# One decay multiplication per head over two PSUM banks, and rewritten step tables, in a retention and expert kernel

## The chip, the cores and the metric

The kernel runs on one core of one Trainium2 chip. The metric is the device time of one execution in microseconds (us). The engines are called as the profile calls them: PE (TensorE, matrix products), ACT (ScalarE), DVE (VectorE), POOL (GpSimd) and SP (SyncE, which starts DMAs).

## The reference

64 images become tokens: a class token, 196 patches and 32 text rows, so T = 229 tokens of D = 192 each. Per image the reference computes a retention layer and a layer of experts:

```
x = [cls, patches @ W + b] + pos, then the text rows       (64, 229, 192)
n = layernorm(x)
q, k = xpos(n @ Wq), xpos(n @ Wk)                          6 heads of 128
v = n @ Wv                                                 6 heads of 64
s = (q k^T) * decay_mask[h]          (229 x 229, causal, per head)
y = group_norm(s @ v) * silu(n @ Wg)
x = x + y @ Wo
n2 = layernorm(x)
x = x + shared_expert(n2) + sum over the routed experts of w_e * expert_e(n2)
```

There is no softmax: the scores of a head are multiplied by its decay mask and go straight into the product with v. The experts are gated linear units whose two halves are clipped; the routing picks experts per token out of groups, by sorting scores.

## The kernel before

The 64 images run as 32 pairs. Two images stand side by side, 458 columns. A causal 229 x 229 matrix of one image takes two column blocks, 229 and 101, in all 330 columns of one PSUM bank, so a head of a pair has two halves, one per image (b = 0, 1), in banks 0 and 1 of the tile psA.

Each engine executes a written-out list of step names, the tables TENSOR, SCALAR, VECTOR, GPSIMD and SYNC (from line 171 on). One run through the lists is a turn. A turn has steps of several pairs: the embedding of the next pair, the retention of pair p, the shared expert and the routing of pair p-1, and the routed tiles of the pair before; a step marked `.late` belongs to the pair that the preceding turn worked on. `program()` (line 625) runs turns 0 to 3, a loop over turns 4 to 30 (27 turns), turns 31, 32 and 33, and then a flush of the tiles that are left. Turn 0 has no experts, and the last two no retention. An engine takes its steps strictly in the order of its list; semaphores hold a step until what it needs is there. So the lists decide what is queued behind a waiting step.

The steps that matter here:

- project.n (PE, lines 1480 to 1484 and 1491 to 1495): five matmuls each into bank n % 4 of psA; n below 12 are queries and keys (head n // 2), 12 to 15 the values of four row blocks.
- change.n (ACT, lines 920 and 921), by_sin.n (POOL, line 797), cos.n (DVE, line 1165), sin.n (DVE, line 1172): the rotation of project.n, whose product stays in PSUM until change.n and cos.n have read it. value.n (ACT, line 927) copies project.12+n.
- score.h.b (PE, lines 1583 and 1584) into bank b of psA. It waits for sin.2h+1, for h = 0 for value.b, and for h above 0 for the masked step that empties its bank.
- masked.h.b (DVE, line 1179): 330 columns of psA times the mask, into prob for even heads and into normed for odd ones.
- mix.c.b (PE, line 1600): the product with v for heads 2c and 2c+1 of image b. retained.c (ACT) and gate_in.c (PE) follow; gate_in.0 and gate_in.1 use banks 0 and 1 again.
- up.i, half.i, prod.i (DVE, line 1413), clip_e.i (line 1423), clip_o.i (line 1418), lin.i (line 1429), tanh.i, glu.i (line 1435), g_turn.i (PE, line 1701), g_copy.i (ACT, line 1042), down.i (PE, line 1710), finish.b (DVE, line 1441): the experts. Groups 0 and 1 are the shared expert, 2 to 5 routed tiles. up.i (PE, lines 1500 to 1504) waits for the prod of the group before it.
- pick.k (DVE, lines 1316 to 1378 and 1246 to 1310): 42 small steps of the routing; pick.0 is line 1321, pick.20 line 1364, pick.14 and pick.15 lines 1236 and 1238 with 256 columns. pos (PE, lines 1720 and 1724) stands between pick.19 and pick.20.
- x_in.a (PE, lines 1670 and 1675), x_hi, x_low.a (PE, lines 1533 and 1535), x_lo: routed tiles turned to columns and split into a high and a low half; turn_2, hi_2, low_2, lo_2 are the same for the shared expert's input and turn_1, hi_1, low_1, lo_1 for the retention's. less_hi is the function behind low_1, low_2 and x_low: it subtracts the high half in PSUM through a product with an identity.
- scatter.n (POOL, line 830) and add.j (POOL, line 841): indirect DMAs. rstd_2 (POOL) feeds norm_2 (ACT).

```
def masked(p, h, b):
    n = 2 * h + b
    dve.wait_ge(s_score, nth(2 * H, p, n))
    ...
    nc.vector.tensor_tensor(prob_of(h, b), psA[:, b, 0:SC], mask[:, h, :], ALU.mult).then_inc(s_prob, 1)
```

Of the kernel before, what the change touches and what calls it, by code (L numbers as in the profile page):

```python
# [165 lines left out]
def in_order(table):  # L166
# [5 lines left out]
    project.0  project.1  turn_2.late  project.2  project.3  low_2.late  project.4  project.5  up.0  project.6  # L172
    project.7  up.1  project.8  project.9  project.10  project.11  project.12  project.13  score.0.0  g_turn.0
    score.0.1  score.1.0  x_in.0  score.1.1  project.14  x_low.0  score.2.0  project.15  up.2  mix.0.0  g_turn.1
    score.2.1  mix.0.1  down.0  up.3  score.3.0  score.3.1  mix.1.0  down.1  g_turn.2  score.4.0  mix.1.1  pos
    score.4.1  score.5.0  down.2  score.5.1  gate_in.0  g_turn.3  mix.2.0  mix.2.1  x_in.1  gate_in.1  head_sums
# [1664 lines left out]
```

## Time and profile before

| | us |
|---|---|
| median of three runs | 2632.53 |
| lowest and highest | 2621.45, 2636.01 |
| the profiled execution | 2637.39 |
| its span | 2635.2 |
| PE, DVE, ACT, POOL busy in the span | 2280.0, 1583.6, 1590.3, 1312.4 |

The profiled execution is 4.9 us over the median. The page gives each engine's busy time and its costliest groups of instructions; windows cut the span into stretches; the waits name, for each stretch without work on an engine, what ended it; a timeline lists the instructions of a stretch in order of their starts, with the idle time ahead of one and its releaser in brackets. Names are those of the program's tiles; a line is that of the kernel before. In the tables of windows, a turn is taken from the start of project.0 to the next one's.

### The profile page before, as it was taken

What the parts mean: (1) busy time and instruction counts of PE and PEld (TensorE: products, weight loads), DVE (VectorE), ACT (ScalarE), POOL (GpSimd) and SP (SyncE); (2) the same over time, 40 slices, a digit from 0 to 9 for tenths busy, and PEclk for the clock granted to TensorE, in tenths of its full rate; (3) what the DMA queues carried; (4) which work ended last, traced back from release to release, by engine and by line L of the source; (5) the groups of instructions that cost most, each with busy time, mean ns of one, the idle gap of its engine ahead of it and who ended that gap; (6) DMA issues with size and microseconds to landing.
All of it is one profiled execution on the core that took longest, in us unless ns stands there. A gap on an engine that the chain in (4) does not pass through costs nothing. (4 is left out here: it accounts for less than half of the span.)

```text
span 2635.2 us, 50884 instructions
## 1 busy us (share of the span) xinstructions
PE 2280.0 (87%) x12896; PEld 1972.9 (75%) x12896; DVE 1583.6 (60%) x4994; ACT 1590.3 (60%) x3899; POOL 1312.4 (50%) x1155
## 2 busy tenths in 40 slices
PE   2789998989999898998999899998999999987574
PEld 1678787877788787877788788777888777876363
DVE  3556676666676666666666666666666667664221
ACT  3446666666666666666666666666666666664232
POOL 0344556555555555555555555655555555553233
PEclk6899999999999999999999999999999999998566
DMA  5401222222222222222212222222212222221222
GB/s 138 110 28 49 55 51 51 58 57 55 41 48 54 54 51 50 56 57 57 52 36 57 53 52 49 54 58 57 55 38 50 54 54 47 52 40 40 59 45 29
DMA packets 162217, 141.64 MB, mean 54 GB/s; under 512 B 20756, under 2 KB 155349, under 8 KB 162166
## 3 DMA queue, kind: packets, MB, share of 16 engines
q1 hardware_dynamic: 114310, 89.95, 12.7%
q0 software_dynamic: 47856, 51.08, 11.3%
q8 instruction: 23, 0.38, 0.1%
q14 instruction: 28, 0.23, 0.0%
HBM read 78.66 MB, written 66.01 MB: 55 GB/s over the span
## 5 line engine op out<-in xcount | busy, mean ns | idle before, releaser
L797 POOL TENSOR_TENSOR swap<-swap,rot_tab 128x458 f32<-128x458 f32 x384 | 453.4, 1229 | 232.8 <-ACT swap L921 225.5
L830 POOL DMA_INDIRECT slots<-x2row,index x254 | 252.0, 992 | 612.3 <-DVE heads L1378 481.5
L841 POOL DMA_INDIRECT out<-hb,tile_id x217 | 359.7, 1657 | 231.2 <-ACT hb L1049 102.9
L1165 DVE TENSOR_TENSOR qk<-psA,rot_tab 128x458 f32<-128x458 f32 x384 | 242.6, 632 | 214.6 <-ACT swap L921 207.9
L1172 DVE TENSOR_TENSOR qk<-qk,swap 128x458 f32<-128x458 f32 x384 | 275.8, 731 | 63.2 <-POOL swap L797 61.8
L920 ACT ACTIVATE swap<-psA 64x458 f32<-64x458 f32 x384 | 211.3, 550 | 137.4 <-DVE qk L1172 110.0
L1516 PE MATMUL psF<-w_tok,patch 128*128 128x192 f32 (+1 forms) x1536 | 256.3, 327 | 2.6 <-DMA patch<-in_patches 2.6
L1710 PE MATMUL psF<-w,gT 97*128 (+1 forms) x746 | 186.1, 372 | 78.4 <-ACT gT L1042 44.9
L1516 PEld LDWEIGHTS psF<-w_tok,patch 128*128 128x128 f32 (+1 forms) x1536 | 251.3, 177 | 3.0 <-DMA patch<-in_patches 2.9
L1480 PE MATMUL psA<-x1A_hi,wA_hi 128*128 128x458 f32 x480 | 205.6, 428 | 41.0 <-DMA w_o<-in_w_o 30.5
L1028 ACT ACTIVATE hb<-psF 128x384 f32<-128x384 f32 x202 | 94.2, 466 | 232.8 <-PE psF L1504 204.7
L1583 PE MATMUL psA<-qk 128*128 128x229 f32 x768 | 223.7, 373 | 2.6 <-DVE prob L1179 2.6
L921 ACT ACTIVATE swap<-psA 64x458 f32<-64x458 f32 x384 | 209.3, 545 | 9.4
L1710 PEld LDWEIGHTS psF<-w,gT 97*128 97x128 f32 x746 | 125.1, 202 | 116.9 <-issue 109.0
L1413 DVE TENSOR_TENSOR hb<-psF,hb 128x384 f32<-128x384 f32 x202 | 105.5, 522 | 159.5 <-ACT hb L1028 146.6
L1042 ACT ACTIVATE gT<-psF 96x256 f32<-96x256 f32 x202 | 72.3, 358 | 191.3 <-PE psF L1701 190.4
L1483 PE MATMUL psA<-x1B,wB_hi 128*128 128x458 f32 x480 | 184.1, 384 | 0.0
L1481 PE MATMUL psA<-x1A_hi,wA_lo 128*128 128x458 f32 x480 | 184.0, 383 | 0.0
L1482 PE MATMUL psA<-x1A_lo,wA_hi 128*128 128x458 f32 x480 | 182.4, 380 | 0.0
L1584 PEld LDWEIGHTS psA<-qk 128*128 128x128 f32 x768 | 145.7, 190 | 2.7
L1480 PEld LDWEIGHTS psA<-x1A_hi,wA_hi 128*128 128x128 f32 x480 | 94.2, 196 | 70.9 <-DMA w_o<-in_w_o 30.9
L1600 PE MATMUL psA<-prob,val 128*64 128x229 f32 (+1 forms) x768 | 141.4, 313 | 3.6 <-ACT val L927 1.3
(241 smaller groups left out, 6050.0 us busy)
## 6 DMA issues: line engine op xcount, KB each, us to landing
patch<-in_patches SPq DMA_DIRECT2D x32, 1176.0 KB, 6.5
xt<-slots SPq DMA_DIRECT2D x245, 100.5 KB, 2.4
out<-hid SPq DMA_DIRECT2D x64, 96.0 KB
out<-hid SPq DMA_DIRECT2D x64, 75.8 KB
slots<-x2row,index POOLq DMA_INDIRECT x254, 2.5
slots<-in_c_fill SPq DMA_DIRECT2D x36, 100.5 KB, 2.5
out<-hb,tile_id POOLq DMA_INDIRECT x217, 3.6
hid<-in_txt SPq DMA_DIRECT2D x64, 24.0 KB
```

The costliest lines, as they stand in the source:

```text
L797: nc.gpsimd.tensor_tensor(s, s, rot_tab[:, k:k + 1, :].to_broadcast([P, 2, T]), ALU.mult).then_inc(s_sin, 1)
L830: nc.gpsimd.indirect_dma_start(slots, bass.IndirectOffsetOnAxis(ap=index[:, slot, c:c + 1], axis=0), x2row[:, c, :], None).then_inc(s_scat ...
L841: nc.gpsimd.indirect_dma_start(out_rows, bass.IndirectOffsetOnAxis(ap=tokens_of[:, j:j + 1], axis=0), hb[:, buffer_of(p, g), j % 2, :], No ...
L920: nc.scalar.activation(swap[0:64, n % 2, :], bank[64:P, 0:TT], ACT.Copy).then_inc(s_swap, 1)
L921: nc.scalar.activation(swap[64:P, n % 2, :], bank[0:64, 0:TT], ACT.Copy).then_inc(s_swap, 1)
L1165: nc.vector.tensor_tensor(qk[:, n, :].rearrange("p (b t) -> p b t", b=2), psA[:, n % 4, 0:TT].rearrange("p (b t) -> p b t", b=2), rot_tab[ ...
L1172: nc.vector.tensor_tensor(qk[:, n, :], qk[:, n, :], swap[:, n % 2, :], ALU.add).then_inc(s_rot, 1)
L1480: nc.tensor.matmul(out, wA_hi[:, w], x1A_hi[:, :], start=True, stop=False)
L1483: nc.tensor.matmul(out, wB_hi[:, w], x1B[:, :], start=False, stop=False)
L1516: last = nc.tensor.matmul(psF[0:m, 2 + b, k * D:(k + 1) * D], patch[:, 2 * c + b, t0:t0 + m], w_tok[:, c, :], start=(c == 0), stop=(c == P ...
L1583: nc.tensor.matmul(psA[:, b, 0:T], k[:, t0:t0 + P], q[:, t0:t0 + T], start=True, stop=True)
L1710: last = nc.tensor.matmul(psF[:, 3, k * D:(k + 1) * D], gT[:, half_of(p, i), k * P:(k + 1) * P], w_2[:, w], start=True, stop=True)
```

## The change

1. The masked step is one per head: it waits for both halves' scores and multiplies 2 x 330 columns of banks 0 and 1 in one DVE instruction, the mask read twice. The semaphore s_prob counts six a pair rather than twelve. So both scores of head h wait for the whole of masked.h-1, mix.c for masked.2c+1, and gate_in.0 and gate_in.1 for masked.5.
2. In less_hi the second matmul, for the last 64 of the 192 rows, contracts over all 128 rows of a tile (x1B_z, x2B_z or xtZ) with 64 columns of the identity, rather than over 64 rows with 128 columns. The rows of ones in x2B_z are set at the start.
3. The five tables are written anew.

```diff
-            def masked(p, h, b):
-                n = 2 * h + b
-                dve.wait_ge(s_score, nth(2 * H, p, n))
+            def masked(p, h):
+
+                dve.wait_ge(s_score, nth(2 * H, p, 2 * h + 1))
                 if h > 1 or later(p):
-                    dve.wait_ge(s_pv, nth(H, p, 2 * (h // 2 - 1) + b))
-                nc.vector.tensor_tensor(prob_of(h, b), psA[:, b, 0:SC], mask[:, h, :], ALU.mult).then_inc(s_prob, 1)
+                    dve.wait_ge(s_pv, nth(H, p, 2 * (h // 2 - 1) + 1))
+                nc.vector.tensor_tensor(probs_of(h), psA[:, 0:2, 0:SC], mask[:, h:h + 1, :].to_broadcast([P, 2, SC]),
+                                        ALU.mult).then_inc(s_prob, 1)
...
                 pe.wait_ge(s_hi, done + copies)
-                nc.tensor.matmul(bankB, ident[0:DB, :], xB, start=False, stop=True, skip_group_check=True).then_inc(s_low, 1)
+                nc.tensor.matmul(bankB[0:DB, :], ident[:, rows], xB, start=False, stop=True, skip_group_check=True).then_inc(s_low, 1)
...
-                    pe.wait_ge(s_prob, nth(2 * H, p, 2 * h - 2 + b))
+                    pe.wait_ge(s_prob, nth(H, p, h - 1))
...
-                pe.wait_ge(s_prob, nth(2 * H, p, 4 * c + 2 + b))
+                pe.wait_ge(s_prob, nth(H, p, 2 * c + 1))
...
-                    pe.wait_ge(s_prob, nth(2 * H, p, 2 * H - 2 + c))
+                    pe.wait_ge(s_prob, nth(H, p, H - 1))
```

The middle of the new TENSOR table and the part of VECTOR that belongs to it:

```
TENSOR  ... project.10  up.1  project.11  project.12  project.13  g_turn.0  score.0.0
    score.0.1  x_in.0  score.1.0  project.14  project.15  score.1.1  x_low.0  score.2.0  mix.0.0  up.2  down.0
    score.2.1  mix.0.1  g_turn.1  score.3.0  up.3  score.3.1  down.1  mix.1.0  score.4.0  g_turn.2  score.4.1  mix.1.1
    pos  score.5.0  down.2  score.5.1  gate_in.0  mix.2.0  mix.2.1  g_turn.3  gate_in.1  x_in.1  gate_in.2 ...
VECTOR  ... prod.1  pick.0  sin.9  pick.1  cos.10  cos.11  masked.0 ... prod.2  finish.0  pick.14  clip_e.2  pick.15  masked.2
    ... finish.1  clip_o.3  pick.20  masked.4 ...
```

In SCALAR, scaled.5.late stands ahead of change.0, g_copy.0 ahead of change.10 and change.11. In GPSIMD, scatter.4 to scatter.7 and add.2 go into the next turn, ahead of rstd_2. In SYNC, load stands behind fetch.0 and the stores behind fetch.5.

DVE, from prod.1 to the first masked steps (L1165 and L1170 are cos, L1172 and L1177 sin, L1179 and L1184 masked; an L1161 or L1166 row is a wait). Before:

```order
L1179 TENSOR_TENSOR prob<-psA,mask 128x330
L1316 REGISTER_ALU
L1334 RECIPROCAL few<-few 128x4
L1161 ISA
L1165 TENSOR_TENSOR qk<-psA,rot_tab 128x458
L1179 TENSOR_TENSOR prob<-psA,mask 128x330
L1316 REGISTER_ALU
L1336 TENSOR_TENSOR lg<-lg,few 128x32
L1423 TENSOR_SCALAR hb<-hb 128x2x96
L1161 ISA
L1165 TENSOR_TENSOR qk<-psA,rot_tab 128x458
L1179 TENSOR_TENSOR normed<-psA,mask 128x330
```

and with the change, from the end of prod.1 on:

```order
L1419 TENSOR_TENSOR hb<-psF,hb 128x384
L1322 REGISTER_ALU
L1326 ISA
L1327 TENSOR_SCALAR x2row<-x2row 128x4
L1177 TENSOR_TENSOR qk<-qk,swap 128x458
L1322 REGISTER_ALU
L1332 TENSOR_REDUCE few<-lg 128x4
L1166 ISA
L1170 TENSOR_TENSOR qk<-psA,rot_tab 128x458
L1166 ISA
L1170 TENSOR_TENSOR qk<-psA,rot_tab 128x458
L1184 TENSOR_TENSOR prob<-psA,mask 128x660
```

Masked.0.0 and masked.0.1 stood ahead of the last two cos steps, between them and behind; now the one masked step of head 0 stands behind both, and pick.0 (L1327) stands just ahead of them.

DVE around pos, whose product L1364 (L1370 with the change) reads. Before:

```order
L1441 TENSOR_TENSOR hid<-psF,hid 128x384
L1178 REGISTER_ALU
L1179 TENSOR_TENSOR prob<-psA,mask 128x330
L1316 REGISTER_ALU
L1364 TENSOR_TENSOR place<-psF,heads 128x32
L1423 TENSOR_SCALAR hb<-hb 128x2x96
L1316 REGISTER_ALU
L1367 TENSOR_TENSOR place<-place,member 128x32
L1178 REGISTER_ALU
L1179 TENSOR_TENSOR prob<-psA,mask 128x330
```

and with the change:

```order
L1447 TENSOR_TENSOR hid<-psF,hid 128x384
L1429 TENSOR_SCALAR hb<-hb 128x2x96
L1322 REGISTER_ALU
L1370 TENSOR_TENSOR place<-psF,heads 128x32
L1183 REGISTER_ALU
L1184 TENSOR_TENSOR prob<-psA,mask 128x660
```

The first half of head 4 stood ahead of pick.20 and the second three steps behind it; now the whole of head 4 stands directly behind pick.20.

PE from score.0.1 on (L1583 and L1584, with the change L1590 and L1591, are a score's two matmuls; the ones over ident and xt are x_in.0). Before:

```order
L1583 MATMUL psA<-qk 128x229
L1584 MATMUL psA<-qk 128x101
L1583 MATMUL psA<-qk 128x229
L1584 MATMUL psA<-qk 128x101
L1660 ISA
L1662 TENSOR_LOAD tile_e
L1662 ISA x2
L1669 ISA
L1670 MATMUL psF<-ident,xt 128x128 x3
L1669 REGISTER_ALU
L1670 MATMUL psF<-ident,xt 128x128
L1675 MATMUL psF<-ident,xt 64x128 x4
```

and with the change:

```order
L1590 MATMUL psA<-qk 128x229
L1591 MATMUL psA<-qk 128x101
L1667 ISA
L1669 TENSOR_LOAD tile_e
L1669 ISA x2
L1676 ISA
L1677 MATMUL psF<-ident,xt 128x128 x3
L1676 REGISTER_ALU
L1677 MATMUL psF<-ident,xt 128x128
L1682 MATMUL psF<-ident,xt 64x128 x4
L1587 REGISTER_ALU
L1590 MATMUL psA<-qk 128x229
```

Score.1.0 stood between score.0.1 and x_in.0 and stands behind x_in.0 now.

## Rows read from the trace of the kernel before

**Rows 1.** The page, part 1: busy us (share of the span) xinstructions of each engine

```profile
PE 2280.0 (87%) x12896; PEld 1972.9 (75%) x12896; DVE 1583.6 (60%) x4994; ACT 1590.3 (60%) x3899; POOL 1312.4 (50%) x1155
```

**Rows 2.** Windows: us, then busy us (xinstructions) by engine, clock, DMA share, GB/s; loop, one turn

```profile
348.99:2342.21 1993.22, 1831.41 (x10692) 1593.89 (x10692) 1298.85 (x4131) 1298.32 (x3213) 1075.01 (x944) 0.99 0.23 52
...
1161.38:1235.54 74.16, 68.29 (x396) 59.41 (x396) 48.57 (x153) 48.09 (x119) 40.00 (x36) 0.98 0.23 52
```

**Rows 3.** Waits of PE in that turn: us in total, times, longest us

```profile
PE psF L1500 <- DVE hb L1413: 1.7, 1, 1.7
...
PE psF L1670 <- ACT gT L1042: 0.7, 1, 0.7
```

**Rows 4.** Line 1321 (pick.0) in the loop: duration ns min/median/max

```profile
L1321 DVE TENSOR_SCALAR x2row<-x2row x27: 867/3129/3155, 360.5 to 2281.5; 128x4 int32<-128x4 int32 x27
```

**Rows 5.** DVE's groups by line and form in the loop: xcount | busy us, mean ns | idle

```profile
L1165 DVE TENSOR_TENSOR qk<-psA,rot_tab 128x458 f32<-128x458 f32 x324 | 204.7, 632 | 177.1 <-ACT swap L921 175.9
L1179 DVE TENSOR_TENSOR normed<-psA,mask 128x330 f32<-128x330 f32 x162 | 80.0, 494 | 16.3 <-PE psA L1584 16.3
...
L1238 DVE TENSOR_TENSOR cmp<-cmp,tie_e 128x256 f32<-128x256 f32 x27 | 11.5, 425 | 0.9
```

**Rows 6.** Timeline of PE in that turn: start us, us, line, operation [idle before]

```profile
1185.67 0.55 PE L1583 MATMUL psA<-qk 128*128 128x229 f32 x2
...
1188.37 0.65 PE L1670 MATMUL psF<-ident,xt 128*128 128x128 f32 x4 [0.35 <-issue]
...
1189.29 0.55 PE L1583 MATMUL psA<-qk 128*128 128x229 f32 x2
...
1190.77 0.39 PE L1533 MATMUL psF<-x,ident 128*128 128x512 f32 x1
...
1191.52 0.65 PE L1583 MATMUL psA<-qk 128*128 128x229 f32 x2
...
1195.66 0.42 PE L1701 MATMUL psF<-ident,hb 128*96 128x128 f32 x2
...
1197.32 0.92 PE L1710 MATMUL psF<-w,gT 97*128 97x192 f32 x4
1197.94 0.47 PE L1500 MATMUL psF<-wA_hi,x 128*128 x1
...
1201.27 0.38 PE L1600 MATMUL psA<-prob,val 128*64 128x229 f32 x1
...
1204.35 0.19 PE L1720 MATMUL psF<-member,strict 128*128 128x40 bf16 x1
...
1204.49 0.63 PE L1583 MATMUL psA<-qk 128*128 128x229 f32 x2
...
1205.16 0.58 PE L1583 MATMUL psA<-qk 128*128 128x229 f32 x2
```

**Rows 7.** Timeline of DVE in that turn

```profile
1198.27 0.56 DVE L1441 TENSOR_TENSOR hid<-psF,hid 128x384 f32<-128x384 f32 x1 [1.47 <-PE psF L1710]
1198.75 0.90 DVE L1179 TENSOR_TENSOR prob<-psA,mask 128x330 f32<-128x330 f32 x2
...
1200.62 0.50 DVE L1179 TENSOR_TENSOR normed<-psA,mask 128x330 f32<-128x330 f32 x1 [0.61 <-PE psA L1584]
...
1204.74 0.19 DVE L1364 TENSOR_TENSOR place<-psF,heads 128x32 f32<-128x32 f32 x1 [0.41 <-PE psF L1724]
...
1205.45 0.50 DVE L1179 TENSOR_TENSOR prob<-psA,mask 128x330 f32<-128x330 f32 x1 [0.25 <-PE psA L1584]
```

**Rows 8.** Timeline of ACT in that turn: value.1 and the second copy of change.11

```profile
1185.87 0.49 ACT L927 ACTIVATE val<-psA 128x384 f32<-128x384 f32 x1 [0.65 <-PE psA L1495]
...
1188.51 0.55 ACT L921 ACTIVATE swap<-psA 64x458 f32<-64x458 f32 x1
```

**Rows 9.** The page, part 5: scatter (L830) on POOL

```profile
L830 POOL DMA_INDIRECT slots<-x2row,index x254 | 252.0, 992 | 612.3 <-DVE heads L1378 481.5
```

**Rows 10.** Windows around a turn's start at 1088.32 us

```profile
1087.38:1090.79 3.41, 3.30 (x9) 2.68 (x10) 0.00 (x0) 2.79 (x7) 1.43 (x3) 0.50 0.64 119
```

More of the change, by code:

```diff
@@ L171 @@
 TENSOR = in_order("""
[L172 to L176, printed above, removed]
@@ L179 @@
+    pos  score.5.0  down.2  score.5.1  gate_in.0  mix.2.0  mix.2.1  g_turn.3  gate_in.1  x_in.1  gate_in.2  x_low.1
+    head_sums  embed.0  up.4  embed.1  g_turn.4  up.5  attn_out.0  attn_out.1  down.3  turn_1  down.4  g_turn.5  low_1
+    down.5
 """)
 SCALAR = in_order("""
-    lo_1.late  norm_2.late  change.0  scaled.5.late  change.1  hi_2.late  change.2  change.3  lo_2.late  change.4
-    change.5  half.0  logits.0  change.6  change.7  logits.1  half.1  change.8  change.9  tanh.0  exp  value.0
@@ L185 @@
-    value.1  change.10  g_copy.0  change.11  x_hi.0  x_lo.0  tanh.1  value.2  value.3  half.2  g_copy.1  retained.0
-    half.3  tanh.2  g_copy.2  retained.1  tanh.3  scaled.2  copy  g_copy.3  retained.2  x_hi.1  x_lo.1  half.4
-    scale_a.0  gate_tanh.0  gate_tanh.1  scale_b.0  scale_b.1  scale_a.1  tanh.4  scale_b.2  scale_a.2  gate_tanh.2
+    lo_1.late  norm_2.late  scaled.5.late  change.0  change.1  hi_2.late  change.2  change.3  lo_2.late  change.4
+    change.5  half.0  logits.0  change.6  change.7  change.8  change.9  tanh.0  half.1  logits.1  value.0  value.1
@@ L188 @@
+    g_copy.0  change.10  change.11  x_hi.0  value.2  exp  value.3  x_lo.0  tanh.1  half.2  g_copy.1  retained.0
+    half.3  tanh.2  g_copy.2  scaled.2  tanh.3  retained.1  gate_tanh.0  g_copy.3  retained.2  x_hi.1  x_lo.1  copy
+    scale_b.0  scale_a.0  scale_a.1  gate_tanh.1  scale_b.1  scale_a.2  half.4  gate_tanh.2  tanh.4  scale_b.2
     g_copy.4  half.5  norm_1  tanh.5  scaled.3  hi_1  scaled.4  g_copy.5
@@ L209 @@
[L209 removed]
+    cos.0  cos.1  sin.0  pick.37.late  sin.1  cos.2  pick.38.late  cos.3  sin.2  pick.39.late  sin.3  pick.40.late
+    cos.4  cos.5  prod.0  sin.4  pick.41.late  sin.5  pick.42.late  clip_o.0  cos.6  cos.7  sin.6  clip_e.0  sin.7
+    lin.0  cos.8  cos.9  glu.0  pick.43.late  sin.8  prod.1  pick.0  sin.9  pick.1  cos.10  cos.11
+    masked.0  pick.2  sin.10  pick.3  clip_o.1  pick.4  fate.0  pick.5  masked.1  pick.6
+    clip_e.1  pick.7  lin.1  pick.8  pick.9  glu.1  pick.11  pick.12  pick.13  prod.2  finish.0  pick.14  clip_e.2
```

53 lines of the change are left out of this document (26 added, 27 removed).

## The prediction

> **What bounds the kernel now.** I read the page first: TensorE (PE) is busy for 2280.0 us of 2635.2 (87%) [rows 1]. The windows show that the loop, turns 4 to 30, is 27 turns in 1993.22 us, so 73.8 us a turn, with PE busy for 1831.41 us of it (92%), DVE and ACT for 65%, at a mean granted clock of 0.99 [rows 2]. So a turn is PE's work plus its gaps, and the change is worth the gaps that it closes and opens. I therefore took one turn apart (1161.38 to 1235.54, 74.16 us). Its PE waits are short; the longest, 1.7 us, is for prod.0 (L1413), which up.1 needs [rows 3]. It comes from pick.0 (L1321), an instruction on 128x4 numbers that stands ahead of prod.0 on DVE and takes 3.1 us in most turns (median 3129 ns), 0.87 us at the least [rows 4].
>
> The rest of PE's row is closed because the twelve masked steps are halves. A score writes bank 0 or 1 of psA; while DVE multiplies one half, PE computes the other, and the next head's first score asks only for the first half. The merged step takes this overlap away: it starts when both scores are done, and both scores of the next head wait for it.
>
> **The merged instruction's price.** No DVE instruction of 660 columns from PSUM is in the trace. Two rows give the slope: 458 columns take 632 ns and 330 take 494 [rows 5], 1.08 ns a column, so 0.85 us for 660. The bounds are 0.71 us (660 columns by the slope alone, with no fixed part) and 0.99 (two of today's). I take 0.85, since the operation and the kinds of source are those of the two rows. A step behind another on DVE starts about 0.08 us before the end shown for that one (L1441 of 1198.27 lasts 0.56, and the next starts at 1198.75 [rows 7]), so DVE saves some 12 x 0.42 - 6 x 0.77 = 0.4 us a turn; but DVE is idle for a third of it.
>
> **The round trip.** Score.4.1 begins at 1204.49 and score.5.0 at 1205.16 [rows 6], a slot of 0.67 us; its masked starts at 1205.45 [rows 7], 0.29 after PE's slot ended. Back from DVE, masked.3.0 ends at 1200.62 + 0.50 [rows 7] and mix.1.0, which waits for it, starts at 1201.27 [rows 6], 0.15 later. With 0.85 between, a head's round trip is 1.29 us, and what PE has to do in it decides. I follow the new tables through the turn, each step beside the turn read:
>
> 1. **Up to score.0.0: -1.7.** Up.0 waits for the last copy of lo_2 on ACT. The new order puts scaled.5 ahead of change.0, but up to lo_2 ACT's list holds the same steps, so up.0 doesn't move. Up.1 now stands behind project.10 and pick.0 behind prod.1: the wait of 1.7 us goes, and score.0.0's place comes at 1183.95 instead of 1185.67 [rows 6]. Pick.0 can hold up sin.9 and cos.10 instead, by up to its 3.1 us; I take nothing for that, and keep it for the upper end.
> 2. **Masked.0: +2.0.** It now stands behind cos.10 and cos.11, which need change.10 and change.11 on ACT, behind value.1 and g_copy.0. From the start of value.1 (1185.87) to the end of change.11 (1188.51 + 0.55) is 3.19 us today [rows 8], with the same work in it. Value.1 comes 1.72 earlier, so change.11 ends at 1187.34. Cos.11 (0.55, its 632 ns less the overlap), masked.0 (0.85) and 0.15 give 1188.9 for score.1.0. Until then PE has g_turn.0, score.0.0, score.0.1 and x_in.0 (1188.37 to 1189.29, 0.92 [rows 6]) and is through at about 1186.4: a wait of 2.5 us. Score.1.0's slot ends at 1189.6; today the same steps are done at 1189.29, where score.1.1 starts. So the lead of 1.7 is spent and 0.3 more.
> 3. **Masked.1: +0.5.** Between score.1.1 and score.2.0 stands x_low.0, 0.75 us (1190.77 to 1191.52 [rows 6]): 1.29 - 0.75.
> 4. **Masked.2: +1.0.** After down.0, DVE has finish.0, pick.14, clip_e.2, pick.15 and masked.2 in that order. Finish.0 starts at 1198.27, 0.33 after down.0's slot (1197.32 to 1197.94) [rows 6, 7]. It takes 0.48 to the next start, two comparisons 0.34 each (425 ns [rows 5] less the overlap), the clip 0.2 (an estimate between them and L1364's 0.19), masked.2 0.85, and 0.15: 2.7 us after down.0. PE has score.2.1, mix.0.1 and g_turn.1, which stand side by side today from 1195.66 to 1197.32, 1.66 us [rows 6].
> 5. **Masked.3: +0.5.** Ahead of mix.1.0 stands down.1, 0.62: a wait of 0.67, where some 0.2 is today.
> 6. **Masked.4: +1.4.** It is queued behind pick.20 (L1364), which waits for pos. Pos starts at 1204.35 and L1364 at 1204.74 [rows 6, 7]; 0.11, 0.85 and 0.15 later is 1.5 after pos starts, and pos holds PE for 0.14.
> 7. **Masked.5: +1.3.** Gate_in.0 follows score.5.1 at once and waits for the whole round trip. Today it asks for masked.5.0, done by then.
> 8. **Gate_in.0 to up.4: -0.3.** Today x_in.1 waits 0.7 for ACT's gT [rows 3]; the new order has mix.2.0 and mix.2.1 ahead of g_turn.3, and gate_in.1 ahead of x_in.1. I give back half.
> 9. **Low halves: -0.1.** Four matmuls a turn contract 128 rows instead of 64. Next to the 128-row neighbour, whose slot is half of x_low's 0.75 or a little less, each may gain about 0.1 us; an engine wait stands behind each. Between 0 and -0.4.
> 10. **Scatter.4 to 7 and add.2 in the next turn, SP's new places: 0.** Rstd_2 on POOL comes behind them, but what it feeds on ACT is queued behind lo_1, and POOL is idle for half of the span [rows 1]. If this cover is gone, four scatters of 0.99 us [rows 9] stand before up.0: 4 us a turn more.
>
> The sum is -1.7 + 2.0 + 0.5 + 1.0 + 0.5 + 1.4 + 1.3 - 0.3 - 0.1 = 4.6 us a turn. The mean turn is 0.3 us shorter than the one read, which would add 0.3; I leave that out against DVE and ACT catching up during the first waits. 27 turns make 124 us. The four written-out turns that have attention and experts get half, 9 us: +133 us. The profiled execution took 2637.39 us (span 2635.2) and would become 2770; the median of the runs, 2632.53, lies 4.9 lower: **2766 us**. With the bounds of the merged instruction, six waits of 0.14 less or more are 0.84 us a turn: 2743 to 2789.
>
> **The clock.** From 1087.38 to 1090.79 the granted clock was 0.50, the lower of the two levels, 1.2 GHz [rows 10], at the start of a turn, after the thinner end of the one before. At half the clock the 3.41 us do the work of 1.7. The loop's mean of 0.99 [rows 2] says that such stretches are few. The new gaps lie in mid-turn. The Trainium skill ("TensorE: Matmul & The Clock Gate", A second HAM failure mode: psum-queue depth-cycling) says that short idle times between groups of matmuls that cycle through PSUM banks can make the clock go back and forth, which speaks against this change; this trace shows its drop at a turn's start, behind a stretch with many gaps, and agrees so far. By that rule the fourth rival's time would come out.
>
> **The rivals.**
> - *The lead stays (faster).* If every masked step is covered, the 1.7 us at up.1 remain. The point that decides is whether masked.0 is done when x_in.0 is (1186.4 in step 2, against 1188.75). For it: the wait is real and its cause is moved away. Against: change.11, cos.11 and 0.85 us lie between. 27 turns of 1.7, a third of it off for turns with a short pick.0, are -31 us, and with all of step 9 -42: about 2595 us.
> - *Nothing to be measured.* DVE's 0.4 us a turn are won and the waits just eat the lead: 31 x 0.4 = 12 us, 2620 us, about the 0.5% that a measurement of this kernel can tell from no change. The Trainium skill ("VectorE: DVE Perf Modes", Rules for kernel authors) tells whoever chains DVE work to minimise the number of instructions. By that rule this case would hold. The rows have DVE busy for 65%, so what one step delays weighs more here than their number.
> - *Half of the waits.* Other engines run ahead while PE waits, and later waits shrink, as that of 0.7 for gT may [rows 3]: 2.3 us a turn, +66 us, 2699 us.
> - *The clock falls in mid-turn too.* Half a stretch to one stretch of 1.7 us a turn is 23 to 46 us more: 2789 to 2812 us.
>
> That the merged instruction is made as two, or takes as long, lies inside the bounds: 2789 us.
>
> **How the numbers follow.** The forecast (2735 to 2790) has 0.52, half of the waits 0.2, the clock 0.14, the lead that stays 0.09, nothing to be measured 0.05. The range leaves out the last two and a little above the clock's case, and takes in half of the upper doubts of steps 1 and 10: 2665 to 2825 us. Faster by over 0.5% has 0.09, within it 0.05, slower 0.86.
>
> **What would show it.** Right: the loop's turn is 78 to 79 us; PE waits for the masked line before score.1.0 (some 2.5 us), score.2.0, score.3.0, mix.1.0, score.5.0 and gate_in.0; up.1 no longer waits for prod.0; DVE has six 128x660 instructions a turn of about 0.85 us; PE's busy time stays near 2280 us. Wrong: no PE wait for masked above 0.3 us, or a turn below 74 us. If masked takes over 1 us, or the loop's mean clock falls below 0.97, the size is off for these reasons.

## The result and the profile after

The changed kernel takes 2887.2 us (median of four runs, 2883.56 to 2891.8) against 2632.59 for the kernel before: 1.0972 times as long, interval 1.0948 to 1.0997. That is 254.6 us more where 133 were forecast, outside the range. The sign was right, the size about half of it.

The page's first part, and the windows of the loop (27 turns), of one turn and of three stretches within it (columns as in [rows 2]):

```profile
PE 2315.6 (80%) x12896; PEld 1989.1 (69%) x12896; DVE 1608.1 (56%) x4802; ACT 1586.1 (55%) x3899; POOL 1301.0 (45%) x1155
```

```profile
376.02:2587.49 2211.47, 1867.58 (x10693) 1610.17 (x10693) 1320.66 (x3969) 1294.42 (x3214) 1065.16 (x945) 0.98 0.21 47
1195.41:1277.23 81.82, 69.38 (x397) 59.87 (x397) 48.73 (x147) 47.95 (x120) 39.27 (x35) 0.97 0.21 47
1219.50:1224.70 5.20, 2.57 (x19) 2.22 (x18) 4.34 (x12) 4.47 (x9) 2.34 (x3) 1.00 0.00 0
1224.70:1226.40 1.70, 1.69 (x7) 1.68 (x8) 0.60 (x2) 0.25 (x1) 0.00 (x0) 0.65 0.00 0
1226.40:1228.10 1.70, 1.70 (x7) 1.70 (x6) 0.00 (x0) 0.61 (x2) 0.00 (x0) 0.50 0.00 0
```

A turn takes 2211.47 / 27 = 81.9 us instead of 73.8. Two things are to be seen. PE's busy time rose by 35.6 us with the same number of matmuls. And the clock of the turn's middle is not full: after a stretch in which PE was busy for 2.57 of 5.20 us, it fell to 0.50, the 1.2 GHz level. Over the loop the granted clock stood at the lower level for 98.6 us, against 47.8 in the kernel before, where the drops came at the start of about every second turn.

The waits of PE over the whole execution (us in total, times, longest):

```profile
PE psA L1590 <- DVE prob L1184: 137.7, 96, 3.2
...
PE psF L1506 <- ACT x2B L1011: 46.2, 32, 1.8
PE psA L1486 <- DVE qk L1170: 34.6, 33, 1.8
...
PE psA L1486 <- DVE normed L1184: 30.0, 32, 0.9
PE psF L1708 <- DVE hb L1441: 28.2, 31, 7.0
PE psA L1497 <- DVE qk L1170: 26.2, 29, 2.4
...
PE psA L1590 <- DVE normed L1184: 21.3, 32, 1.0
...
PE psA L1607 <- DVE normed L1184: 9.5, 32, 1.0
```

Four of these lines wait for the masked line L1184 (prob or normed): 137.7 + 30.0 + 21.3 + 9.5 = 198.5 us, 6.2 us in each of 32 turns with attention. Before, the same stood at 2.6 us; its lines that matter:

```profile
PE psF L1500 <- DVE hb L1413: 31.8, 19, 1.7
...
PE psF L1526 <- ACT hb L1049: 27.0, 30, 2.9
...
PE psF L1670 <- ACT gT L1042: 22.0, 35, 0.7
...
PE psA L1491 <- DVE qk L1165: 13.1, 32, 1.6
...
PE psA L1583 <- DVE prob L1179: 2.6, 3, 1.2
```

So of the idle time, 196 us came with the masked step: the merge and its new places in the lists together, which the first experiment takes apart. The waits for qk (a cos step) at a projection rose from 14.7 (the line above and one of 1.6) to 60.8, the one for x2B (lo_2 on ACT) at up.0 from 5.7 to 46.2, the one for glu's hb (L1441) at g_turn from 9.9 in 4 waits to 28.2 in 31, mostly at g_turn.0. In return, the waits at up.1 (31.8), at turn_2 (27.0) and at x_in.1 (22.0) went down to 3.4, 1.2 and 4.9.

The merged instruction, for even heads (durations ns min/median/max; for odd heads the median is 846):

```profile
L1184 DVE TENSOR_TENSOR prob<-psA,mask x96: 833/841/846, 96.5 to 2637.0; 128x660 f32<-128x660 f32 x96
```

It takes 0.84 us where 0.85 was taken. Pick.0 (L1327 now) takes 0.16 us (median 157 ns) instead of 3.1. One turn, from 1195.41, at the places of [rows 6]:

```profile
1205.00 0.45 PE L1506 MATMUL psF<-wA_hi,x2A_hi 128*128 128x392 f32 x1 [1.75 <-ACT x2B L1011]
...
1212.34 0.45 PE L1486 MATMUL psA<-x1A_hi,wA_hi 128*128 128x458 f32 x1 [1.08 <-DVE qk L1170]
...
1217.33 0.41 PE L1497 MATMUL psA<-wA_hi,x1A_hi 128*128 128x384 f32 x1 [0.86 <-DVE qk L1170]
...
1220.31 0.55 PE L1590 MATMUL psA<-qk 128*128 128x229 f32 x2
...
1224.71 0.69 PE L1590 MATMUL psA<-qk 128*128 128x229 f32 x2 [2.16 <-DVE prob L1184]
...
1225.48 0.67 PE L1497 MATMUL psA<-wA_hi,x1A_hi 128*128 128x384 f32 x1
...
1227.23 0.52 PE L1497 MATMUL psA<-wA_hi,x1A_hi 128*128 128x384 f32 x1
...
1230.42 0.66 PE L1590 MATMUL psA<-qk 128*128 128x229 f32 x2 [0.45 <-DVE normed L1184]
...
1237.18 0.65 PE L1590 MATMUL psA<-qk 128*128 128x229 f32 x2 [0.93 <-DVE prob L1184]
...
1241.34 0.41 PE L1607 MATMUL psA<-prob,val 128*64 128x229 f32 x1 [0.26 <-DVE normed L1184]
...
1245.77 0.66 PE L1590 MATMUL psA<-qk 128*128 128x229 f32 x2 [1.13 <-DVE prob L1184]
...
1248.82 0.48 PE L1486 MATMUL psA<-x1A_hi,wA_hi 128*128 128x458 f32 x1 [0.94 <-DVE normed L1184]
```

and two rows of the kernel before that answer to it, the second matmul of x_low.0 and gate_in.0:

```profile
1191.09 0.50 PE L1535 MATMUL psF<-x,ident 64*128 64x512 f32 x1
...
1207.00 0.48 PE L1480 MATMUL psA<-x1A_hi,wA_hi 128*128 128x458 f32 x1
```

From the turn's start to each place, before and after, with the same work done up to it (work that comes later in the kernel before is added there: at score.0.0 g_turn.0's 0.21 us, at score.2.0 project.15's 0.95, at mix.1.0 down.1's 0.62; score.3.0's place is there up.3's start, score.1.0's end the start of score.1.1):

| place | before | after | later by | forecast |
|---|---|---|---|---|
| score.0.0 | 24.50 | 24.90 | 0.4 | -1.7 |
| score.1.0 done | 27.91 | 30.07 | 2.2 | 0.3 |
| score.2.0 | 31.09 | 35.01 | 3.9 | 0.8 |
| score.3.0 | 36.56 | 41.77 | 5.2 | 1.8 |
| mix.1.0 | 40.51 | 45.93 | 5.4 | 2.3 |
| score.5.0 | 43.78 | 50.36 | 6.6 | 3.7 |
| gate_in.0 | 45.62 | 53.41 | 7.8 | 5.0 |
| end of the turn | 74.16 | 81.82 | 7.7 | 4.6 |

From score.2.0 on, the rows go down nearly as the forecast does (3.8 more against 3.8). The miss lies above: 2.1 us by score.0.0, and another 1.2 between score.1.0 and score.2.0.

### The profile page after: what moved, and what is told of

It reads as the page before. It is cut to its first block and busy times, and to the rows that moved or that the text cites. A ratio compares the mean times of both kernels' runs of the same rounds, so it can differ in the third digit from the quotient of the medians.

```text
span 2885.7 us, 50610 instructions
## 1 busy us (share of the span) xinstructions
PE 2315.6 (80%) x12896; PEld 1989.1 (69%) x12896; DVE 1608.1 (56%) x4802; ACT 1586.1 (55%) x3899; POOL 1301.0 (45%) x1155
## 5 line engine op out<-in xcount | busy, mean ns | idle before, releaser
L801 POOL TENSOR_TENSOR swap<-swap,rot_tab 128x458 f32<-128x458 f32 x384 | 467.4, 1373 | 206.8 <-ACT swap L925 202.2
L1170 DVE TENSOR_TENSOR qk<-psA,rot_tab 128x458 f32<-128x458 f32 x384 | 243.8, 635 | 358.4 <-ACT swap L925 353.4
L845 POOL DMA_INDIRECT out<-hb,tile_id x217 | 362.9, 1672 | 170.9 <-issue 91.2
L1590 PE MATMUL psA<-qk 128*128 128x229 f32 x768 | 235.7, 390 | 159.0 <-DVE prob L1184 137.7
L1177 DVE TENSOR_TENSOR qk<-qk,swap 128x458 f32<-128x458 f32 x384 | 317.2, 828 | 17.5 <-POOL swap L801 17.5
L924 ACT ACTIVATE swap<-psA 64x458 f32<-64x458 f32 x384 | 211.4, 550 | 189.1 <-DVE qk L1177 168.6
L1486 PE MATMUL psA<-x1A_hi,wA_hi 128*128 128x458 f32 x480 | 203.2, 423 | 102.4 <-DVE qk L1170 34.6
L1522 PE MATMUL psF<-w_tok,patch 128*128 128x192 f32 (+1 forms) x1536 | 264.8, 330 | 2.8 <-DMA patch<-in_patches 2.5
L1590 PEld LDWEIGHTS psA<-qk 128*128 128x128 f32 x768 | 125.6, 194 | 197.2 <-DVE prob L1184 130.4
L1591 PEld LDWEIGHTS psA<-qk 128*128 128x128 f32 x768 | 151.5, 197 | 3.9
```

What stands on the lines that cost most here:

```text
L801: nc.gpsimd.tensor_tensor(s, s, rot_tab[:, k:k + 1, :].to_broadcast([P, 2, T]), ALU.mult).then_inc(s_sin, 1)
L845: nc.gpsimd.indirect_dma_start(out_rows, bass.IndirectOffsetOnAxis(ap=tokens_of[:, j:j + 1], axis=0), hb[:, buffer_of(p, g), j % 2, :], No ...
L924: nc.scalar.activation(swap[0:64, n % 2, :], bank[64:P, 0:TT], ACT.Copy).then_inc(s_swap, 1)
L1170: nc.vector.tensor_tensor(qk[:, n, :].rearrange("p (b t) -> p b t", b=2), psA[:, n % 4, 0:TT].rearrange("p (b t) -> p b t", b=2), rot_tab[ ...
L1177: nc.vector.tensor_tensor(qk[:, n, :], qk[:, n, :], swap[:, n % 2, :], ALU.add).then_inc(s_rot, 1)
L1486: nc.tensor.matmul(out, wA_hi[:, w], x1A_hi[:, :], start=True, stop=False)
```

## The experiments

Times are medians; each group of up to four kernels ran beside the kernel before on the same chip (2628 to 2635 us). The changed kernel ran in a group of its own, so a difference from its 2887.2 us is uncertain by some 5 us. Theory A was: the merged step's round trips, a slower rotation chain and a drop of the clock share the loss.

**The masked step cut into halves again**, in the new lists.

```diff
-    masked.0  pick.2  sin.10 ...
+    masked.0.0  masked.0.1  pick.2  sin.10 ...
```

> The changed kernel with the masked step cut into its two halves again (twelve of 330 columns, both halves where the one step stood in the list, a head's scores and mix asking for one half as before); new lists and new low halves stay. Theory A (the merged step's round trips, the clock drop behind the first of them, and a slower rotation chain share the loss): the waits for the masked step were 198 us in all; the halves save about 0.4 us at heads 0, 2 and 4, where DVE's queue sets the time, 0.5 at heads 1 and 3 and 1.1 at head 5, 3.4 us a turn, and up to 1.0 more if the clock stays up: 2750 to 2785 us. Rival B (the rewritten lists cost nearly all of it by themselves): 2850 us or more. Rival C (the merge costs all of it): 2640 us or less.

Measured: 2781.06 us (ratio 1.0575). 106 us of the loss are the merge as it stands in these lists; some 150 us remain with the halves, and this although the low halves, which save some 15 us by themselves (below), are in it; so the lists have a price of their own. The expectation held. PE's waits for the masked line are still there:

```profile
PE psA L1589 <- DVE prob L1184: 110.2, 94, 2.9
...
PE psA L1589 <- DVE normed L1184: 12.8, 24, 0.6
```

These are 123 us, of 198.5 with the merged step. So the greater part of the waits for the masked step comes from its new place in the lists, and about 75 us from the merge. Before score.1.0 PE still waits 1.91 us (median) with halves, 2.16 with the merged step.

**The merge alone**, in the lists before.

```diff
-    masked.1.0 ... masked.1.1  pick.11 ...
+    ... masked.1  pick.11 ...
```

> The kernel before with the merged masked step alone, at the place of the second half in the list before; low halves and all other lists as before. Theory A: six waits of about 1.1 to 1.3 us (1.0 at mix.1.0 more than now) where PE has no other work between, and none where it has (heads 1 and 2): 3.5 to 4.9 us a turn, 2740 to 2785 us, and no slower rotation chain, so score.0.0 stays where it was. Rival B (lists): within 20 us of the kernel before. Rival C: 2850 us or more.

Measured: 2802.88 us (1.0649), 175 us more, past the upper end by 18. Its waits of PE for the masked step:

```profile
PE psA L1586 <- DVE prob L1181: 90.1, 66, 1.8
...
PE psA L1603 <- DVE normed L1181: 43.0, 32, 1.5
...
PE psA L1483 <- DVE normed L1181: 30.0, 32, 0.9
```

163 us, at the four places where PE has next to nothing else to do (heads 0 and 4 in the first line). The last two lines, mix.1.0 and gate_in.0, are 1.3 and 0.9 us a time, near the round trip of 1.29 and below it. At heads 1 and 2, with 1.7 and 3.2 us of other work between, there is no wait. That is the rule of the prediction's round trip, on another order. The merge costs 175 us in the old lists and 106 in the new ones. That is not because the new ones cover it: there PE waits 123 us for the masked step with halves already, and the merge adds to waits that exist. With the merged step, the new lists, low halves included, are 84 us slower than the old ones.

**Score.1.0 behind project.14 and project.15.**

```diff
-    score.0.1  x_in.0  score.1.0  project.14  project.15  score.1.1
+    score.0.1  x_in.0  project.14  project.15  score.1.0  score.1.1
```

> The changed kernel with score.1.0 moved behind project.14 and project.15 on PE. Theory A with the clock: the wait of 2.2 us before score.1.0 is filled by the two projections, which run at the full clock again (0.95 us each instead of 1.75 and 1.2 to the next start): 2.5 to 3 us a turn less, 2795 to 2810 us, and no stretch at a granted clock of 0.5 in mid-turn. If the clock plays no part (the gap is filled, but the projections' length has another cause): 1.9 us a turn, 2825 us, project.14 still 1.5 us or longer. If another wait (masked.1) takes it all: 2870 us or more.

Measured: 2813.35 us (1.0695), 74 us less than the change, 3 us past the expected band. Project.14 and project.15 take 1.15 and 0.96 us to the next start, and in the turn looked at the clock of the middle was 1.00; but project.0 and project.1 at a turn's start became slower (1.38 and 1.91 us to the next start, medians, instead of 1.15 and 1.06), so a part of what was won in the middle went back there.

**POOL's list of before** in the changed kernel.

```diff
-    scatter.4.late ... add.2.late  by_sin.0  by_sin.1  add.3.late  by_sin.2  by_sin.3  add.4.late  by_sin.4  by_sin.5
-    add.5.late  by_sin.6  by_sin.7  add.6.late  by_sin.8 ...
+    rstd_2.late  add.3.late  by_sin.0  by_sin.1  by_sin.2  by_sin.3  add.4.late  by_sin.4  by_sin.5  add.5.late
+    by_sin.6  by_sin.7  by_sin.8  by_sin.9  add.6.late ...
```

> The changed kernel with POOL's list of before (adds 4 and 5 behind by_sin.3 and by_sin.5, add.6 behind by_sin.9, scatters 4 to 7 and add.2 in their own turn). Theory D (the rotation chain is slow because POOL waits for an add's landing ahead of by_sin.6 and by_sin.8): the waits for qk at project.10 and project.12 (1.1 and 0.9 us a turn) go or fall below 0.5, score.0.0 starts 1 to 2.6 us earlier, 2805 to 2855 us. Rival E (up.1's new place and DVE's list alone set it): 2875 us or more, the two waits as they are.

Measured: 2839.0 us (1.0795), 48 us less. Of the two waits for qk, the one at project.10 fell from 34.6 to 9.6 us, the one at project.12 nearly stayed (26.2 to 23.2). Theory D held for the first, and score.0.0 started 1.6 us earlier (median of twenty turns).

**Masked.0 ahead of cos.10 and cos.11.**

```diff
-    cos.10  cos.11  masked.0
+    masked.0  cos.10  cos.11
```

> The changed kernel with masked.0 ahead of cos.10 and cos.11 on DVE. Theory A: it then waits only for score.0.1, starts some 2 us earlier, so PE's wait of 2.2 us before score.1.0 falls to 0.2 to 0.5, the clock stays up there, and project.14 and project.15 take 0.95 us each: 2.5 to 3.2 us a turn less, 2790 to 2810 us. If the two cos steps, now 0.8 us later, hold up project.14 instead: 2830 to 2860 us. If masked.0 isn't set by its place: 2880 us or more.

Measured: 2814.35 us (1.0688), 73 us less, 4 us past the slow end of the first case. The wait before score.1.0 fell from 2.2 to 0.2 us, so masked.0's place did set it. About 0.8 us came back before score.2.0, whose wait for masked.1 grew from 0.65 to 1.42 (medians).

**Masked.2 and masked.4 ahead of the steps that queued before them.**

```diff
-    prod.2  finish.0  pick.14  clip_e.2  pick.15  masked.2
+    prod.2  masked.2  finish.0  pick.14  clip_e.2  pick.15
...
-    pick.20  masked.4
+    masked.4  pick.20
```

> The changed kernel with masked.2 ahead of finish.0, pick.14, clip_e.2 and pick.15, and masked.4 ahead of pick.20. Theory A (the steps queued ahead of them set these two waits): the wait before score.3.0 (1.1 us) goes, as mix.0.1, g_turn.1 and their 1.6 us cover a round trip of 1.29; the one before score.5.0 (1.27) falls to about 0.45, as mix.1.1 and pos cover 0.85: 1.9 us a turn less, 2820 to 2835 us. If the round trip itself is what these waits are, or the steps put behind them are missed elsewhere: 2865 us or more.

Measured: 2885.46 us (1.0949), nothing won. The theory's account of these two waits fell by half: they went from 1.1 and 1.3 us (medians, counted from the end of PE's slot before; the rows' idle time is 0.15 less) to 0.76 and 0.87, not to 0 and 0.45. What is left has a reason in the code: masked.2 overwrites prob, so it waits for mix.0.1, and masked.4 for mix.1.1; with halves, each half waits for its own mix. The trace bears it out, with two waits of DVE for a mix (L1606) in each of 32 turns, where the changed kernel has two in all:

```profile
DVE prob L1183 <- PE psA L1606: 72.4, 64, 3.3
```

Only 0.26 and 0.14 us of PE's work lie between these and the next score. A second prob buffer, to prove what it would win, was not tried. And the 0.7 us that were won there didn't shorten the turn. The loop:

```profile
376.89:2586.00 2209.11, 1900.92 (x10692) 1639.36 (x10692) 1326.99 (x3969) 1295.64 (x3213) 1066.18 (x945) 0.96 0.21 47
```

The loop's clock is 0.96 instead of 0.98, and PE's busy time in it 1900.92 us instead of 1867.58. In one turn the clock is at 0.54 in its start (1194.37 to 1197.77) as well as at 0.65 in its middle (1224.37 to 1227.77); project.0 to project.1 takes 1.95 us (median), where the changed kernel takes 1.15. Why it falls twice here isn't settled.

**Pick.0 behind sin.5 in the kernel before**, nothing else.

```diff
-    cos.4  pick.0  cos.5  prod.0  sin.4  clip_e.0  sin.5  clip_o.0
+    cos.4  cos.5  prod.0  sin.4  clip_e.0  sin.5  pick.0  clip_o.0
```

> The kernel before with pick.0 behind sin.5 instead of between cos.4 and cos.5, nothing else. Theory: its 3.1 us are DVE standing until POOL's two by_sin are done; behind sin.5 those are done, so it takes 0.2 to 0.9 us, no turn has the wait of 1.7 us at up.1, all turns are of the 73.1 us kind: 17 turns of 1.1 us, about 2608 us. If the stall moves with it, or the next step takes it over: 2620 us or more.

Measured: 2637.71 us (1.0012, interval 0.9999 to 1.0024): nothing won. Pick.0 takes 0.46 us, up.1 starts at 13.9 us of its turn instead of 15.8, and then project.12 waits for a cos step: 37.9 us in all instead of 13.1. Score.0.0 starts 0.6 us earlier, not 1.7. So the lead of step 1 isn't there in the old lists either.

**The low halves alone**, in the kernel before.

```diff
-                nc.tensor.matmul(bankB, ident[0:DB, :], xB, ...)
+                nc.tensor.matmul(bankB[0:DB, :], ident[:, rows], xB, ...)
```

> The kernel before with the low halves alone changed (128 rows against 64 columns of the identity, rows of ones set at the start). Theory A: 0 to 0.1 us for each of four a turn, each with an engine's wait behind it, so within 12 us of the kernel before. If the 128-row form costs: 2640 us or more; if it gains all it can, 0.4 us a turn: 2616 us.

Measured: 2618.69 us (0.9942, interval 0.9926 to 0.9958): 15 us, 0.5 us a turn, past the upper bound of step 9 (0.4) instead of its 0.1. It is faster than both kernels, by 0.6% against the one before. x_low.0 there, two matmuls and the score behind them:

```profile
1178.13 0.39 PE L1535 MATMUL psF<-x,ident 128*128 128x512 f32 x1
1178.36 0.40 PE L1537 MATMUL psF<-x,ident 128*64 128x512 f32 x1
1178.59 0.55 PE L1585 MATMUL psA<-qk 128*128 128x229 f32 x2
```

The slots are 0.23 us each. Before, the second one was 0.43 (1191.09 to 1191.52), and the one ahead of it 0.32 [rows 6]. The Trainium skill (TensorE: Matmul & The Clock Gate, LDWEIGHTS) says that loading weights takes time by their columns and not by the rows contracted. The loads on record agree (medians: 183 ns for 64 rows with 128 columns, 188 for 128 with 128, 133 for 128 rows with 64 columns). The loads differ by 0.05 us only, the slots by 0.20, and the neighbour with 128 rows and 128 columns has a slot of 0.23 too. The rest goes with the 64 rows: behind that product the next load, the score's, starts only at 1191.52, as the slot ends, and in this run at 1178.36, together with the product. Why is not shown.

**A third buffer for the rotation's swapped halves**, in the changed kernel and in the one with the low halves alone.

```diff
+        def swap_of(n, rows=slice(0, P)):
+            if n % 3 == 2 and n < 11:
+                return third[rows, :]
+            return swap[rows, 0 if n == 11 else n % 3, :]
...
-                    act.wait_ge(s_rot, nth(2 * H, p, n - 2))
+                first = {0: -1, 1: -2, 2: -1, 11: 9}.get(n, n - 3)
+                    act.wait_ge(s_rot, nth(2 * H, p, first))
```

> The changed kernel with a third buffer for the rotation's swapped halves (change.2, 5 and 8 write into prob, idle at that time), so that change.n waits for sin.n-3 instead of sin.n-2. Theory F (the rotation's ring of two buffers paces project.10 to 13): the waits for qk at project.10 and project.12, 60 us in all, go, score.0.0 starts 1.5 to 2.6 us earlier, 2805 to 2840 us. Rival G (POOL's adds, standing between the by_sin steps, pace it whatever the buffers): 2870 us or more, ACT's waits for sin moved to DVE's waits for by_sin.

Measured: 2890.67 us (1.0981). Theory F fell: ACT's waits for sin went from 168.6 to 119.5 us, and DVE waits 60.1 us for by_sin instead of 17.5.

> The kernel before with the 128-row low halves and the third swap buffer. Theory F: the 1.7 us wait at up.1 hangs on pick.0 and stays in the long turns, so little is won: 2600 to 2619 us. If the ring sets more of the turn than that: below 2595 us.

Measured: 2686.94 us (1.0207), slower than the kernel before and than the low halves alone, with 63.3 us of waits for a cos step at project.12 to 15 instead of 13.1. Why a buffer more makes it slower isn't settled.

And with pick.0 moved as well:

```diff
-    cos.4  pick.0  cos.5 ... sin.5  clip_o.0
+    cos.4  cos.5 ... sin.5  pick.0  clip_o.0
```

> The kernel before with the 128-row low halves, the third swap buffer and pick.0 behind sin.5. Theory F: with pick.0 out of the way and the ring widened the lead of step 1 appears, score.0.0 at 22.5 to 23 us after the start of a turn, and it isn't lost behind halves: 2585 to 2600 us, faster than both kernels. If the chain is paced by something else, score.0.0 stays at 23.7: 2612 us or more.

Measured: 2629.13 us (0.9989, interval 0.9974 to 1.0004). Up.1 starts at 13.8 us of the turn, and score.0.0 at 25.5 (medians): later than before. Pick.0 was not out of the way: it takes some 3.2 us in 17 of 31 turns here, where it stands behind sin.5, and project.12 waits 51.3 us in all. So the run doesn't test the lead with both obstacles gone; it shows only that up.1's earlier start doesn't bring score.0.0 forward.

**POOL's list and the values first, both at once.**

```diff
-    score.0.1  x_in.0  score.1.0  project.14  project.15  score.1.1
+    score.0.1  x_in.0  project.14  project.15  score.1.0  score.1.1
...
-    add.5.late  by_sin.6  by_sin.7  add.6.late  by_sin.8  by_sin.9
+    add.5.late  by_sin.6  by_sin.7  by_sin.8  by_sin.9  add.6.late
```

> The changed kernel with POOL's list of before and score.1.0 behind project.14 and project.15 on PE, both at once. If the two losses are separate they add, 74 and 48 us less: 2765 us. If the clock falls at a turn's start instead (as it began to with values first), 20 to 40 us of it come back: 2785 to 2805 us.

Measured: 2780.29 us (1.056): 107 us less, where the two alone sum to 122. They are mostly separate losses, with some 15 us given back, between the two cases.

**No adds.** This leaves the routed experts' rows out of the output, and with them the adds' transfers.

```diff
-                nc.gpsimd.indirect_dma_start(out_rows, ..., compute_op=ALU.add).then_inc(s_add, 16)
+                pool.sem_inc(s_add, 16)
```

> The changed kernel without its adds: POOL counts each add as landed and issues no DMA, so the routed experts' rows are left out of the output. Theory G (POOL's adds, each waiting for the landing of the one before, hold up the by_sin steps and, through the buffers of hb, the half steps on ACT ahead of the change steps, and so set when project.10 and project.12 may start): the two waits for qk, 60 us in all, fall below 15, score.0.0 starts 1.6 to 2.6 us earlier: 2800 to 2840 us. Rival H (the order of DVE and ACT alone): waits as they are, 2870 us or more.

Measured: 2759.54 us (1.0495), 128 us less, more than expected. Its waits at the projections:

```profile
PE psA L1484 <- DVE qk L1168: 9.1, 28, 1.6
...
PE psA L1495 <- DVE qk L1168: 1.6, 1, 1.6
```

The two waits for qk are 10.7 us in all (60.8 with adds), and score.0.0 starts at 22.8 us of its turn: the prediction's step 1 had 22.6.

The same edit in the kernel before:

> The kernel before without its adds in the same way. Theory G: here the adds cost less, as the wait at up.1 for pick.0 comes first and stays or falls (POOL starts its by_sin steps earlier): 2600 to 2630 us. If the adds pace both kernels alike: 2580 us or less.

Measured: 2574.3 us (0.9761), 60 us less than with adds, inside the second case. Pick.0 takes 0.61 us, up.1 no longer waits, and score.0.0 starts at 22.3 us of its turn instead of 24.3: without adds a lead like step 1's is there. So the adds cost the kernel before 60 us and the changed one 128, the flush's adds in both; in the loop alone they cost 38 (1993.2 to 1955.1) and 88 (2211.5 to 2123.2). The difference, 50 us or 1.9 a turn, is what the loop of the changed kernel also wins with POOL's list of before (2211.5 to 2161.0). Without adds the change costs 185 us.

**Up.1 back behind project.7** in the changed kernel.

```diff
-    project.7  project.8  project.9  project.10  up.1  project.11
+    project.7  up.1  project.8  project.9  project.10  project.11
```

> The changed kernel with up.1 back behind project.7 on PE. Theory G: PE's order there isn't what sets score.0.0, the chain of change, by_sin, sin and cos is: up.1 is done while PE would wait at project.10, score.0.0 moves by less than 0.5 us, 2875 to 2890 us. Rival I (up.1 gave project.10 its cover, and 1.2 us are lost by its move): 2840 to 2860 us.

Measured: 2883.73 us (1.0947). Project.10 has no wait now, project.12 has one of 2 us, and score.0.0 starts at 25.7 us of the turn, no earlier: up.1's place is not the cause.

## Why the prediction missed, by its own steps

**Steps 1 and 10 failed.** Step 1 let the wait of 1.7 us at up.1 turn into a lead at score.0.0; step 10 put POOL's new list at nothing, and it costs some 50 us. Step 1 was right that up.0 doesn't move (9.6 us after the turn's start, 9.9 before; its new wait is PE being through with the steps ahead of it earlier) and that the wait at up.1 goes. But in the turn read the 1.7 us come back behind it, as 1.08 at project.10, 0.86 at project.12 (0.18 before) and 0.48 at g_turn.0, which waits for glu.0. POOL in the turn of above:

```profile
1202.75 2.33 POOL L801 TENSOR_TENSOR swap<-swap,rot_tab 128x458 f32<-128x458 f32 x2
...
1207.17 2.69 POOL L801 TENSOR_TENSOR swap<-swap,rot_tab 128x458 f32<-128x458 f32 x2
1211.13 1.57 POOL L845 DMA_INDIRECT out<-hb,tile_id  x1 [1.26 <-DMA out<-hb,tile_id]
1212.15 2.70 POOL L801 TENSOR_TENSOR swap<-swap,rot_tab 128x458 f32<-128x458 f32 x2
1215.97 1.57 POOL L845 DMA_INDIRECT out<-hb,tile_id  x1 [1.12 <-DMA out<-hb,tile_id]
1217.00 2.70 POOL L801 TENSOR_TENSOR swap<-swap,rot_tab 128x458 f32<-128x458 f32 x2
```

The by_sin pairs (L801) start 4.4, 5.0 and 4.8 us after one another. Ahead of each stands an add (L845), and the ones of 1211.13 and 1215.97 waited 1.26 and 1.12 us, until the add before had landed. Before, one add stood ahead of by_sin.0 and two among by_sin.0 to by_sin.9, ahead of by_sin.4 and by_sin.6; now there are four among them, ahead of 2, 4, 6 and 8, and add.2 ahead of by_sin.0, so that an add's landing holds up the next. In the kernel before, PE's wait at up.1 held up the pairs instead (here by_sin.6 and by_sin.8 with their second ones):

```profile
1178.89 2.22 POOL L797 TENSOR_TENSOR swap<-swap,rot_tab 128x458 f32<-128x458 f32 x2 [0.64 <-ACT swap L921]
1182.84 2.23 POOL L797 TENSOR_TENSOR swap<-swap,rot_tab 128x458 f32<-128x458 f32 x2 [1.73 <-ACT swap L921]
```

There the pairs start 4.4, 4.4, 5.5 and 4.0 us after one another, the 5.5 with that wait in it. By_sin.8 starts 21.5 us into the turn before (1182.84) and 21.6 with the change (1217.00): on POOL the lead is gone already. In the changed kernel without adds the pairs are 4.0 to 4.1 us apart:

```profile
1170.53 2.23 POOL L801 TENSOR_TENSOR swap<-swap,rot_tab 128x458 f32<-128x458 f32 x2 [1.73 <-ACT swap L923]
1174.64 2.23 POOL L801 TENSOR_TENSOR swap<-swap,rot_tab 128x458 f32<-128x458 f32 x2 [1.89 <-ACT swap L923]
```

Every pair that POOL delays comes late in sin, which frees the swap buffers for the next change steps and, through these, the PSUM banks for the next projections. DVE also stands beside a pair of by_sin. In the changed kernel, cos.7 with one source in PSUM, and two instructions with two SBUF sources, sin.6 and glu.0:

```profile
1212.70 0.63 DVE L1170 TENSOR_TENSOR qk<-psA,rot_tab 128x458 f32<-128x458 f32 x1 [0.51 <-ACT swap L925]
...
1213.92 1.45 DVE L1177 TENSOR_TENSOR qk<-qk,swap 128x458 f32<-128x458 f32 x1 [0.58 <-POOL swap L801]
...
1218.24 1.68 DVE L1441 SCALAR_TENSOR_TENSOR hb<-hb 128x192 f32<-128x192 f32 x1
```

All three run beside a pair of POOL's. Cos.7 takes its usual 0.63 us. Sin.6 and glu.0 take 1.45 and 1.68 us, where 0.73 and 0.47 are the means of the kernel before, and they end 0.5 and 0.2 us after POOL's pair. Pick.0's 3.1 us before also ended with POOL's pair: in each of the 17 turns in which it took over 3 us, 0.04 us behind the second by_sin. It fell to 0.61 without adds. The Trainium skill (SBUF — State Buffer, SBUF: two separate sides) says that POOL and a DVE instruction with two SBUF inputs exclude each other for a whole instruction; the rows agree with it for these. I had read pick.0 as a cause of its own and moved it away, where it was a sign of POOL's pace. That the adds pace the chain is shown (no adds; POOL's list before); how much of it goes by sin coming late and how much by DVE's standing is open. ACT's half steps, which wait for an add to free a buffer of hb, have little part: six such waits, 18 us in all, are on record in the changed kernel.

**The second miss is the clock.** It was a rival of its own with 0.14, and it came together with the forecast instead of in its place: project.14 and project.15 take 1.75 and 1.5 us in stretches granted 0.65 and 0.50, 1.3 us more than at the full clock. The turn read of the kernel before had a drop of its own, at its start. Over the loop the lower level has 50.8 us more than before (98.6 against 47.8), and half of that, 25 us or 0.9 a turn, is an estimate of what the clock cost: the rival's size (0.85 to 1.7 a turn) was right, at its lower end. The loop's mean clock is 0.98, so the prediction's own sign for this (below 0.97) didn't show it; PE's busy time did, which was to stay near 2280 us. A forecast of many new gaps should have had it in the sum. The rule that the prediction took from the Trainium skill (TensorE: Matmul & The Clock Gate, A second HAM failure mode: psum-queue depth-cycling) pointed there. The trace agrees: more gaps, and 98.6 us at the lower level instead of 47.8. The rival's time, 2789 to 2812 us, fell short as well.

**Right in mechanism and size:** the instruction's price (0.84), and the waits: before score.1.0 2.2 us (2.5 forecast), score.2.0 0.45 (0.5), score.3.0 0.93 (1.0), gate_in.0 0.94 (1.3), score.5.0 1.13 (1.4). Mix.1.0 waits 0.26, 0.2 more than before, where 0.5 was to be added. In steps 4 and 6 the size was right and the cause half: DVE's queue gives some 0.35 us of each, the rest goes with prob's reuse, which the prediction didn't see; that these terms came out is in part luck. **Mis-sized:** step 9, 0.5 us instead of 0.1, and the turns outside the loop: 9 us were taken, but the spans differ by 32 there, 27 of it before turn 4 (376.0 against 349.0). The range's upper end doesn't follow from its reason either: half of the doubts of steps 1 and 10 (3.1 and 4 us) in 27 turns is 96 us, which ends near 2860 and not at 2825.

In the two profiled executions the span grew by 250.5 us: idle time 215 (250.5 less 35.6 of busy), to which the masked step gave 196, the projections 46, up.0 and g_turn 59, while up.1, turn_2 and x_in.1 gave back 71 and small ones 15; and 36 us of busy time. Some 25 of these are matmuls at half the clock. For the rest the rows show one candidate: the first matmul behind a wait holds PE longer (0.29 us from 1205.00 to the next start in up.0, where the same one without a wait takes 0.17 to 0.18), and there are more waits now. That was not tested.

## What to carry to other kernels

Merging two instructions that work on two buffers removes the overlap between them: count the round trip of the merged one against the work that the waiting engine has in between, before counting the instruction that is saved. Then price its place in the list by itself: here 123 of 198 us of these waits stayed when the merge was undone. When a wait is taken away, follow every engine that feeds the same place for what is late next; here a long instruction on DVE was only the visible end of a DMA queue on a third engine. An edit of a list is priced for each engine's own list, also where that engine is idle for half of the time.
